# Value products from two-byte operands in a fused cross-attention and FFN kernel

## Chip, cores and metric

The kernel runs on one core of a Trainium2 chip. The metric is the device time of one execution in microseconds (us). A core has five engines with queues of their own: PE (TensorE, matrix products), ACT (ScalarE), DVE (VectorE), POOL (GpSimd) and SP (SyncE, which here issues the DMAs).

## The reference

For each of 32 batch elements ("batches" below) x, the keys' source (side) and the grid's source (ctx) are 256 x 256. With 16 heads of 64 columns:

```python
z = layernorm(x)
q = z @ Wq.T + bq
k = concat(side @ Wk.T + bk, ctx @ Wgk.T + bgk)        # 512 keys
v = concat(side @ Wv.T + bv, ctx @ Wgv.T + bgv)
att = softmax(where(mask, -inf, q k^T / 8) on the first 256 keys, plain on the other 256)
y = x + (att @ v, heads joined) @ Wo.T + bo
out = y + ffn(layernorm(y))                            # fp8-rounded 256 x 256 product, bf16 bias
```

All of attention is float32. The kernel keeps that precision by splitting a float32 number into a high part in the reduced form fp32r and a low rest, and by adding the products of the parts.

## The kernel before, in words

One program with a queue of instructions per engine. The order on every queue is written out by hand: a prologue, a first batch, a function `batch` that a loop runs for batches 1 to 30, a last batch and a tail. Semaphores tie the queues together. A batch is worked through in four groups of four heads (n = 0 to 3); a group's projections run ahead of its heads, group 0 of the next batch at the end of this one.

Scores. `chunk` (L906) computes on PE a projection of 256 columns for all rows into one of six PSUM banks: kinds q, k0, k1, v0, v1 per group, `wo0_prev` and `wo1_prev` (the output projection of the batch before, in float32), `zt_next` and `ff_prev`. `run_chunk` (L950; its products at L893) issues 12 matmuls for a chunk. Keys go through ACT (`copy_keys`, L1193) into the ring `kv_out` of four buffers, values through DVE, which adds the bias (`copy_values`, L1592); POOL then makes the parts, `kv_hi_of` (L699, a copy to fp32r) and `kv_lo_of` (L705, source minus that copy). `scores` (L984, products at L1009) computes a pair of heads for a tile of 128 queries into two banks.

Softmax of a tile of 128 queries x 512 keys: DVE adds the mask and takes the smallest (`mins`, L1666; scores are kept negated), ACT takes the exponential and its sum (`exps`, L1208) and scales the sum by 2^-14 (`sscale`, L1216), DVE inverts it (`recip`, L1674), ACT writes the probability times 2^14 in fp16 (`his16`, L1225), and DVE writes what fp16 left over, in fp16 too (`los16`, L1681), which frees the score bank. So a probability stands in `p16` as a high and a low fp16 part.

Outputs. SP issues a DMA transpose of these two parts (`turns`, L483) into `pt16`, both with four slots, one for each of two heads and two query tiles. Then the transposed tile is **widened**: `convs` on ACT for query tile 0 (L1241) and on POOL for tile 1 (L713) multiplies 128 x 1024 fp16 numbers by 2^-14 and writes them as fp32r into `pt`. `outputs` (L1026) computes for a head, per block of 128 keys, two matmuls of 256 columns: the stationary operand is 64 columns of values' high part beside 64 of their low part (`v_hl`), the moving operand once the high and once the low part of the probabilities. Rows 0 to 63 of the result hold the products with the high part of the values, rows 64 to 127 those with the low part. ACT copies the lower half out (`o_los`, L1233), DVE adds the two (`o_adds`, L1695) into `o_t`.

A transpose waits until the widening of the same slot, a pair of heads earlier, has read it. The widening waits for the outputs of the pair before (`o_full`), since `pt` has one buffer per head of a pair. `outputs` waits for both widenings (`conv_done`), for the value parts (`kv_ready`) and for `o_adds` of the head two before it.

```python
for kt in range(KT):
    for part in range(2):
        last = mm(ps_o[:, h % 2, 0:S], v_hl[:, n % 2, kt, i, :], pt[:, h % 2, part, kt, :],
                  start=(kt == 0 and part == 0), stop=(kt == KT - 1 and part == 1))
```

Of the kernel before, what the change touches and what calls it, by code (L numbers as in the profile page):

```python
# [34 lines left out]
P = 128  # L35
B, S, D, H = 32, 256, 256, 16
DK = 64
# [9 lines left out]
TURNING = 2 * QT  # L47
POOL_WIDENS = ()
# [47 lines left out]
}  # L96
SCORE_BANK = {
# [100 lines left out]
def xattn_ffn_kernel(nc, x, side_t, ctx_t, mask, wq_t, bq, wk_t, bk, wgk_t, bgk, wv_t, bv, wgv_t, bgv,  # L198
                     wo_t, bo, ffn_w, s_in, s_k, ffn_bias, out):
    with ExitStack() as ctx:  # L200
# [53 lines left out]
        v_hl = sb("v_hl", [P, 2, KT, GH, 2 * DK], F32R)  # L254
# [3 lines left out]
        pt = sb("pt", [P, 2, 2, KT, S], F32R)  # L258
# [7 lines left out]
        pt16 = sb("pt16", [P, TURNING, 2 * KT, P], F16)  # L266
# [20 lines left out]
        conv_done = {e: sem(f"conv_done_{e}") for e in ("act", "pool")}  # L287
# [103 lines left out]
        def slot(h, t):  # L391

            return 2 * t + h % 2

        def widened(h, t):

            return (pt[:, h % 2, :, :, t * P:(t + 1) * P].rearrange("p a k s -> p (a k) s"),
                    pt16[:, slot(h, t), :, :])
# [7 lines left out]
        def _(sp):  # L406
# [68 lines left out]
            def turns(c, h, t):  # L475
# [7 lines left out]
                sp.dma_start_transpose(pt16[:, slot(h, t), :, :],  # L483
# [26 lines left out]
            load_weight("gv", 1)  # L510
            load_const(bo_rows[:], row(bo, D), rows_loaded)
# [3 lines left out]
            turns(p, 16, 0)  # L515
            turns(p, 17, 0)
# [27 lines left out]
            turns(f, 6, 0)
            turns(f, 7, 0)
            turns(f, 6, 1)
            turns(f, 7, 1)
            turns(f, 8, 0)
            turns(f, 9, 0)
            load_mask(f, 6)  # L550
            turns(f, 8, 1)
            turns(f, 9, 1)
# [1507 lines left out]
```

## Time and profile before

| | |
|---|---|
| median of 3 runs | 2559.98 us (2559.11 to 2560.72) |
| the profiled execution | 2556.95 us |
| its span, first to last instruction | 2555.2 us |
| mean granted TensorE clock | 0.981 |
| busy share PE, DVE, ACT, POOL | 89%, 87%, 94%, 76% |
| DMA engines, mean busy share | 67.2% |

The profile shows one execution. A busy time is the union of an engine's instructions; PE's matmuls are pipelined, so one lasts longer than the distance to the next. PEld is TensorE's weight load. "Releaser" is what ended an engine's idle time. In the table of groups a row reads: line, engine, operation, output <- inputs, shape, count | busy us, mean ns of one | idle us just before them and who ended it. The name `pt` there stands for `pt` and `pt16` alike, and `p` for `p16`, since buffer numbers are left out.

### The profile page before, as it was taken

How to read it: one execution, taken by the hardware profiler on the slowest of the kernel's cores; microseconds unless marked ns; L12 is line 12 of the kernel's file. 1: busy time of each engine (PE TensorE's matmuls, PEld its weight loads, DVE VectorE, ACT ScalarE, POOL GpSimd, SP SyncE). 2: the span in 40 equal slices, each digit the busy share in tenths (PEclk: the TensorE clock that was granted, in tenths of full speed). 3: DMA queues.
4: the chain of work that ended last, by engine and by line, in shares of the span. 5: the costliest groups of instructions: out<-in, count | busy, mean ns of one | idle time of the engine just before them, and what ended most of it. 6: DMA issues, size and time to landing. Idle time of an engine off the chain costs nothing.

```text
span 2555.2 us, 66293 instructions
## 1 busy us (share of the span) xinstructions
PE 2264.4 (89%) x16128; PEld 1929.4 (76%) x16128; DVE 2233.1 (87%) x5280; ACT 2399.7 (94%) x5456; POOL 1935.6 (76%) x2050
## 2 busy tenths in 40 slices
PE   5798988989998899988989888999989899988995
PEld 5677877777777777777778777787777787777774
DVE  7889888989888998888988889888889888898886
ACT  6999999999999999999999999999999999999995
POOL 4687777877778877778877778777788777787774
PEclk8999999999999999999999999999999999999998
DMA  6776666676666666666666666766666666667674
GB/s 177 137 136 137 134 139 138 138 142 134 136 135 138 138 140 133 138 133 141 134 137 133 140 139 133 143 129 138 132 142 135 139 134 134 137 132 143 131 128 89
DMA packets 1178192, 347.95 MB, mean 136 GB/s; under 512 B 1106992, under 2 KB 1176624, under 8 KB 1178160
## 3 DMA queue, kind: packets, MB, share of 16 engines
q1 hardware_dynamic: 1178160, 347.59, 67.2%
q8 instruction: 13, 0.21, 0.0%
q14 instruction: 19, 0.16, 0.0%
HBM read 66.40 MB, written 8.39 MB: 29 GB/s over the span
## 4 chain that ended last, share of the span: by engine, by line
PE 35%; ACT 19%; issue 15%; DVE 14%; DMA 9%; SPq 8%; ACTq 1%; DVEq 0%; POOL 0%; POOLq 0%
PE ps_work L893 11%; PE ps_work L977 9%; PE ps_work L1009 7%; PE ps_o L1026 7%; ACT ps_work L1208 7%; DMA pt<-p 5%; SPq L483 5%; DVE p L1681 4%; ACT p L1225 4%; DVE ps_work L1666 4%; DMA x_sb<-x_dram 3%; ACT pt L1241 3%; ACT kv_out L1193 2%; SPq L434 2%; DVE kv_out L1592 1%
## 5 line engine op out<-in xcount | busy, mean ns | idle before, releaser
L713 POOL TENSOR_SCALAR pt<-pt 128x1024 fp32r<-128x1024 f16 x512 | 547.4, 1069 | 344.3 <-DMA pt<-p 305.1
L1681 DVE SCALAR_TENSOR_TENSOR p<-ps_work,recips,p 128x512 f16<-128x512 f32 x1024 | 750.5, 743 | 39.6 <-ACT p L1225 37.9
L1225 ACT ACTIVATE p<-ps_work,recips 128x512 f16<-128x512 f32 x1024 | 671.5, 686 | 41.9 <-DVE recips L1674 28.1
L1208 ACT ACTIVATE ps_work<-ps_work,neg_max 128x512 f32<-128x512 f32 x1024 | 678.7, 664 | 25.9 <-DVE neg_max L1666 17.3
L1666 DVE CUSTOM_DVE_ANT_1 ps_work<-ps_work,mask_sb 128x512 f32<-128x512 f32 x896 | 605.7, 702 | 61.9 <-PE ps_work L1009 53.2
L1026 PE MATMUL ps_o<-pt,v_hl 128*128 128x256 f32 x4096 | 592.8, 291 | 66.9 <-ACT pt L1241 30.9
L1026 PEld LDWEIGHTS ps_o<-pt,v_hl 128*128 128x128 f32 x4096 | 528.1, 193 | 127.7 <-issue 110.7
L1241 ACT ACTIVATE pt<-pt 128x1024 fp32r<-128x1024 f16 x512 | 538.3, 1061 | 25.4 <-DMA pt<-p 17.4
L1009 PE MATMUL ps_work<-k_hi,q_hi 64*128 64x512 f32 x1024 | 257.3, 498 | 143.3 <-DVE p L1681 122.6
L705 POOL TENSOR_TENSOR k_lo<-kv_out,k_hi 128x512 fp32r<-128x512 f32 x256 | 339.0, 1324 | 16.1
L705 POOL TENSOR_TENSOR v_hl<-kv_out,v_hl 128x512 fp32r<-128x512 f32 x256 | 329.7, 1288 | 15.7
L1009 PEld LDWEIGHTS ps_work<-k_hi,q_hi 64*128 64x128 f32 x1024 | 98.8, 187 | 243.2 <-DVE p L1681 134.7
L699 POOL TENSOR_SCALAR k_hi<-kv_out 128x512 fp32r<-128x512 f32 x256 | 164.5, 643 | 93.5 <-ACT kv_out L1193 88.5
L977 PE MATMUL ps_work<-wo_sb,o_t 128*128 128x256 f32 x992 | 230.5, 385 | 1.8
L1695 DVE TENSOR_TENSOR o_t<-ps_o,o_lo 64x256 f32<-64x256 f32 x480 | 199.4, 415 | 36.7 <-ACT o_lo L1233 24.7
L1193 ACT ACTIVATE kv_out<-ps_work,qk_bias 128x256 f32<-128x256 f32 x512 | 215.8, 481 | 9.7 <-PE ps_work L893 8.9
L977 PEld LDWEIGHTS ps_work<-wo_sb,o_t 128*128 128x128 f32 x992 | 183.4, 190 | 48.6 <-issue 26.1
L1208 ACT ACTIVATION_READ_ACCUMULATOR ps_work<-ps_work,neg_max 128x1 f32 x1024 | 212.6, 208 | 0.0
L699 POOL TENSOR_SCALAR v_hl<-kv_out 128x512 fp32r<-128x512 f32 x256 | 158.9, 621 | 70.7 <-DVE kv_out L1592 55.7
L1009 PE MATMUL ps_work<-k_hi,q_lo 64*128 64x512 f32 x1024 | 207.9, 399 | 0.0
L1009 PE MATMUL ps_work<-k_lo,q_hi 64*128 64x512 f32 x1024 | 207.6, 397 | 0.0
L1233 ACT COPY o_lo<-ps_o 64x256 f32<-64x256 f32 x512 | 185.3, 368 | 13.7 <-PE ps_o L1026 2.8
(120 smaller groups left out, 5613.2 us busy)
## 6 DMA issues: line engine op xcount, KB each, us to landing
mask_sb<-mask_dram SPq DMA_DIRECT2D x256, 128.0 KB, 2.5
pt<-p SPq DMA_TRANSPOSE x1024, 3.1
x_sb<-x_dram SPq DMA_DIRECT2D x32, 256.0 KB, 3.0
side_raw<-side_t_dram SPq DMA_DIRECT2D x32, 256.0 KB, 3.0
scr_b<-ctx_t_dram SPq DMA_DIRECT2D x32, 256.0 KB, 3.1
out_dram<-y SPq DMA_DIRECT2D x31, 256.0 KB, 2.3
wo_sb<-wo_t_dram SPq DMA_DIRECT2D x1, 1024.0 KB, 6.2
z<-xq SPq DMA_TRANSPOSE x64, 2.4
```

Source lines behind the costliest of these rows:

```text
L699: nc.gpsimd.tensor_scalar(hi, src, 1.0, 0.0, ALU.mult, ALU.add).then_inc(kv_hi_part, 1)
L705: nc.gpsimd.tensor_tensor(lo, src, hi.bitcast(F32), ALU.subtract).then_inc(kv_ready, 1)
L713: nc.gpsimd.tensor_scalar(dst, src, 1.0 / P_SCALE, 1.0, ALU.mult, ALU.mult).then_inc(conv_done["pool"], 1)
L893: last = mm(dst, a(t), c(t), start=(n == 1), stop=(n == 3 * DT))
L977: last = mm(dst, o_t[:, p, tile], wo_sb[:, p, :], start=(p == 0), stop=(p == H // 2 - 1))
L1009: last = mm(ps_work[:, banks[e], :], q[own, n % 2, a, rows], k[own, n % 2, a, :], start=(i == 0), stop=(i == 2))
L1026: last = mm(ps_o[:, h % 2, 0:S], v_hl[:, n % 2, kt, i, :], pt[:, h % 2, part, kt, :], start=(kt == 0 and part == 0), stop=(kt == KT - 1 an ...
L1208: nc.scalar.activation(s, s, ACT.Exp, bias=neg_max[:, h % HEADS, t:t + 1], scale=-1.0, accum_out=sums[:, h % HEADS, t:t + 1]).then_inc(exp ...
L1225: nc.scalar.activation(p16[:, slot(h, t), 0, :], ps_work[:, SCORE_BANK[h % H // 2, t, h % 2], :], ACT.Copy, scale=recips[:, h % HEADS, t:t ...
L1241: nc.scalar.activation(dst, src, ACT.Copy, scale=1.0 / P_SCALE).then_inc(conv_done["act"], 1)
L1666: V.tensor_tensor_reduce(out=s, in0=s, in1=mask_sb[:, row::MASK_ROWS - row, :], scale=MASK_STEP, scalar=SCORE_LIMIT, op0=ALU.add, op1=ALU.min,
L1681: V.scalar_tensor_tensor(out=p16[:, slot(h, t), 1, :], in0=ps_work[:, SCORE_BANK[h % H // 2, t, h % 2], :], scalar=recips[:, h % HEADS, t: ...
```

## The change

The transposed fp16 probabilities go into the value products as they are; `convs` and the fp32r buffer `pt` are gone. The values are held as **three bf16 parts** and a block of zeros, 4 x 64 columns per head (`v_parts`). A block of 128 keys now takes three matmuls: parts 0 and 1 with the high probabilities, parts 0 and 1 with the low ones, part 2 beside the zeros with the high ones. The factor 2^-14 moves to `o_los` and `o_adds`.

The parts come about in five steps in place of three: DVE's `copy_values` as before, ACT's `v_first` (cast to bf16), POOL's `kv_hi_of` (the source minus part 0, in place in `kv_out`), POOL's `v_second` (cast to bf16), POOL's `kv_lo_of` (the rest, bf16). The zeros are written once.

`p16` and `pt16` have twice as many slots. A transpose waits for the outputs of the head two pairs before. All the orders written out by hand are new, and so are the tables that give each chunk and each score tile its PSUM bank; PE computes the scores of the next batch's second pair before the loop's end, and `outputs` of heads 14 and 15 come before the loop's end. `scores` also waits for fewer semaphores where one covers another. The diff without the lists of orders and banks:

```diff
-TURNING = 2 * QT
-POOL_WIDENS = ()
+TURNING = 4 * QT
...
+    def turned(self, h):
+        return 16 * (H // 4 * self.b + h // 4)
...
-        v_hl = sb("v_hl", [P, 2, KT, GH, 2 * DK], F32R)
+        v_parts = sb("v_parts", [P, 2, KT, GH, 4 * DK], BF16)
-        pt = sb("pt", [P, 2, 2, KT, S], F32R)
-        pt16 = sb("pt16", [P, TURNING, 2 * KT, P], F16)
+        pt16 = sb("pt16", [P, 2, QT, 2, 2, KT, P], F16)
...
         def slot(h, t):
-            return 2 * t + h % 2
+            return h // 2 % 2 * 2 * QT + 2 * t + h % 2
...
+        def v_columns(kind, n, part):
+            i = int(kind[1])
+            v = v_parts[:, n % 2, 2 * i:2 * i + 2, :, :].rearrange("p k h d -> p (k h) d")
+            return v[:, :, part * DK:(part + 1) * DK]
...
             def turns(c, h, t):
-                if some(c.head(h) - 1):
-                    by = widener(h - 2, t)
-                    wait_apart(sp, "sp", conv_done[by], c.widened(by, h - 2, t))
+                if some(c.pair(h) - 1):
+                    wait_apart(sp, "sp", o_full[h % 2], c.pair(h) - 1)
                 wait_apart(sp, "sp", lo16_done, c.tile(h, t) + 1)
...
+            nc.gpsimd.memset(v_parts[:, :, :, :, 3 * DK:4 * DK].rearrange("p a k h d -> p (a k h) d"), 0.0).then_inc(v_zeros, 1)
...
             def kv_hi_of(c, kind, n):
...
+                else:
+                    v = v_source(c, kind, n)
+                    pool.wait_ge(v_first_done, c.through((kind, n), V_KINDS))
+                    nc.gpsimd.tensor_tensor(v, v, v_columns(kind, n, 0), ALU.subtract).then_inc(kv_hi_part, 1)
+
+            def v_second(c, kind, n):
+                if (kind, n) in c.chunks:
+                    wait_apart(pool, "pool", kv_hi_part, c.through((kind, n), KV))
+                    nc.gpsimd.tensor_scalar(v_columns(kind, n, 1), v_source(c, kind, n), 1.0, 0.0,
+                                            ALU.mult, ALU.add).then_inc(v_second_done, 1)
...
+                    pool.wait_ge(v_second_done, c.through((kind, n), V_KINDS))
+                    nc.gpsimd.tensor_tensor(v_columns(kind, n, 2), v_source(c, kind, n), v_columns(kind, n, 1),
+                                            ALU.subtract).then_inc(kv_ready, 1)
...
-            def convs(c, h, t):
-                if c.has_head(h) and widener(h, t) == "pool":
...
-                    nc.gpsimd.tensor_scalar(dst, src, 1.0 / P_SCALE, 1.0, ALU.mult, ALU.mult).then_inc(conv_done["pool"], 1)
...
             def outputs(c, h):
...
-                for by in ("pool", "act"):
-                    if by in (widener(h, 0), widener(h, 1)):
-                        pe.wait_ge(conv_done[by], c.widened(by, h, QT - 1))
+                for t in range(QT):
+                    pe.wait_ge(p16_turned[slot(h, t)], c.turned(h) + 16)
+                n_done = 0
                 for kt in range(KT):
-                    for part in range(2):
-                        last = mm(ps_o[:, h % 2, 0:S], v_hl[:, n % 2, kt, i, :], pt[:, h % 2, part, kt, :],
-                                  start=(kt == 0 and part == 0), stop=(kt == KT - 1 and part == 1))
+                    for v_cols, part in ((slice(0, P), 0), (slice(0, P), 1), (slice(P, 2 * P), 0)):
+                        n_done += 1
+                        last = mm(ps_o[:, h % 2, 0:S], v_parts[:, n % 2, kt, i, v_cols],
+                                  pt16[:, h // 2 % 2, :, h % 2, part, kt, :],
+                                  start=(n_done == 1), stop=(n_done == 3 * KT))
...
-                    nc.scalar.copy(o_lo[:, h % 2, :], ps_o[DK:P, h % 2, 0:S]).then_inc(olo_done[h % 2], 1)
-            def convs(c, h, t):
...
-                    nc.scalar.activation(dst, src, ACT.Copy, scale=1.0 / P_SCALE).then_inc(conv_done["act"], 1)
+                    nc.scalar.activation(o_lo[:, h % 2, :], ps_o[DK:P, h % 2, 0:S], ACT.Copy,
+                                         scale=1.0 / P_SCALE).then_inc(olo_done[h % 2], 1)
+            def v_first(c, kind, n):
+                if (kind, n) in c.chunks:
+                    act.wait_ge(chunk_free[BANK[kind, n]], c.through((kind, n)))
+                    nc.scalar.copy(v_columns(kind, n, 0), v_source(c, kind, n)).then_inc(v_first_done, 1)
...
-                    V.tensor_tensor(dst, ps_o[0:DK, e, 0:S], o_lo[:, e, :], ALU.add).then_inc(o_done[e], 1)
+                    V.scalar_tensor_tensor(out=dst, in0=ps_o[0:DK, e, 0:S], scalar=1.0 / P_SCALE,
+                                           in1=o_lo[:, e, :], op0=ALU.mult, op1=ALU.add).then_inc(o_done[e], 1)
```

The order of the instructions at two places. First PE, in the loop, at the scores of heads 12 and 13 and the outputs of head 8. Before:

```order
L1009 MATMUL ps_work<-k_hi,q_hi 128x512 [waits lo16_done]
L1009 MATMUL ps_work<-k_hi,q_hi 128x512
L1009 MATMUL ps_work<-k_hi,q_lo 128x512 x2
L1009 MATMUL ps_work<-k_lo,q_hi 128x512 x2
L1018 REGISTER_ALU
L1026 MATMUL ps_o<-pt,v_hl 128x256 [waits conv_done_pool,conv_done_act,o_done0,kv_ready]
L1026 MATMUL ps_o<-pt,v_hl 128x256 x7
```

After the change:

```order
L1007 MATMUL ps_work<-k_hi,q_hi 128x512 [waits chunk_free0,lo16_done]
L1007 MATMUL ps_work<-k_hi,q_hi 128x512
L1007 MATMUL ps_work<-k_hi,q_lo 128x512 x2
L1007 MATMUL ps_work<-k_lo,q_hi 128x512 x2
L1016 REGISTER_ALU
L1022 ISA [waits o_done0,kv_ready]
L1027 MATMUL ps_o<-pt16,v_parts 128x256 [waits p16_turned2,p16_turned0]
L1027 MATMUL ps_o<-pt16,v_parts 128x256 x11
```

Eight matmuls become twelve, and PE's first one waits for the two transposes themselves in place of the two widenings. Both tiles of these scores now stand ahead of the outputs; before, one did.

Second POOL, in the loop, where the value parts of groups 1 and 2 are made. Before:

```order
L699 TENSOR_SCALAR v_hl<-kv_out 128x8x64 [waits chunk_free3]
L704 REGISTER_ALU
L705 TENSOR_TENSOR v_hl<-kv_out,v_hl 128x8x64 [waits kv_hi_part]
L382 ISA
L699 TENSOR_SCALAR k_hi<-kv_out 128x512 [waits chunk_free1]
L704 REGISTER_ALU
L705 TENSOR_TENSOR k_lo<-kv_out,k_hi 128x512 [waits kv_hi_part]
L382 ISA [waits o_full0]
L713 TENSOR_SCALAR pt<-pt16 128x8x128 [waits p16_turned2]
```

After the change:

```order
L704 TENSOR_TENSOR kv_out<-kv_out,v_parts 128x512 [waits v_first_done]
L703 REGISTER_ALU
L704 TENSOR_TENSOR kv_out<-kv_out,v_parts 128x512 [waits v_first_done]
L374 REGISTER_ALU
L709 TENSOR_SCALAR v_parts<-kv_out 128x8x64 [waits kv_hi_part]
L374 REGISTER_ALU
L709 TENSOR_SCALAR v_parts<-kv_out 128x8x64 [waits kv_hi_part]
L721 TENSOR_TENSOR v_parts<-kv_out,v_parts 128x8x64 [waits v_second_done]
```

The widening is gone from POOL; the parts of a value chunk take three instructions in place of two, and the chunks v1 of group 1 and v0 of group 2 are worked on by turns: both first subtractions, both copies, then the last subtraction of the first of them, which releases head 4.

## Rows read from the trace of the kernel before

**Rows 1.** The page, part 1: busy us, share of the span, instructions.

```profile
PE 2264.4 (89%) x16128; PEld 1929.4 (76%) x16128; DVE 2233.1 (87%) x5280; ACT 2399.7 (94%) x5456; POOL 1935.6 (76%) x2050
```

**Rows 2.** Line L980, FFN matmuls of two batches: ns min/median/max, starts in us.

```profile
L980 PEld LDWEIGHTS ps_work<-ffn_q,z x4: 95/98/98, 177.7 to 178.0; 128*128 128x128 bf16 x4
L980 PE MATMUL ps_work<-ffn_q,z x4: 272/272/283, 177.7 to 178.1; 128*128 128x256 bf16 x4
...
L980 PE MATMUL ps_work<-ffn_q,z x4: 393/418/418, 2436.1 to 2436.8; 128*128 128x256 bf16 x4
```

**Rows 3.** Windows, one stretch of 29 batches; columns in the first line.

```profile
core 0: us, PE busy (x) PEld busy (x) DVE busy (x) ACT busy (x) POOL busy (x), PEclk, DMA share, GB/s
...
177.70:2436.10 2258.40, 2040.74 (x14618) 1738.95 (x14616) 2004.04 (x4757) 2163.95 (x4932) 1758.50 (x1858) 0.99 0.67 137
```

**Rows 4.** Chain of waits, 1127 to 1152 us: start, us, engine, tile and line.

```profile
1127.33 0.96 PE ps_work L1009 x6
...
1132.77 3.71 PE ps_work L977 x16
1136.49 1.42 PE ps_work L893 x12
1137.91 0.94 PE ps_o L1026 x8
1138.85 1.60 PE ps_work L1009 x12
...
1151.41 0.98 PE ps_work L1009 x6
```

**Rows 5.** Groups by line: the widenings, and the output matmuls with their weight loads.

```profile
L1026 PE MATMUL ps_o<-pt,v_hl 128*128 128x256 f32 x4096 | 592.8, 291 | 66.9 <-ACT pt L1241 30.9 <-DVE o_t L1695 28.9 <-POOL pt L713 5.5
L713 POOL TENSOR_SCALAR pt<-pt 128x1024 fp32r<-128x1024 f16 x512 | 547.4, 1069 | 344.3 <-DMA pt<-p 305.1 <-PE ps_o L1026 9.3 <-PE ps_work L980 5.0
L1241 ACT ACTIVATE pt<-pt 128x1024 fp32r<-128x1024 f16 x512 | 538.3, 1061 | 25.4 <-DMA pt<-p 17.4 <-PE ps_o L1026 7.9
L1026 PEld LDWEIGHTS ps_o<-pt,v_hl 128*128 128x128 f32 x4096 | 528.1, 193 | 127.7 <-issue 110.7 <-DVE o_t L1695 14.6 <-POOL v_hl L705 1.3
```

**Rows 6.** Groups by line, ACT: a scaled activation and a cast of 128x512.

```profile
L1225 ACT ACTIVATE p<-ps_work,recips 128x512 f16<-128x512 f32 x1024 | 671.5, 686 | 41.9 <-DVE recips L1674 28.1 <-DMA pt<-p 6.5
...
L1177 ACT CAST zt_hi<-ps_work 128x512 fp32r<-128x512 f32 x32 | 18.8, 586 | 11.2 <-PE ps_work L956 10.4
```

**Rows 7.** Groups by line, POOL: the two parts of a value chunk.

```profile
L705 POOL TENSOR_TENSOR v_hl<-kv_out,v_hl 128x512 fp32r<-128x512 f32 x256 | 329.7, 1288 | 15.7
...
L699 POOL TENSOR_SCALAR v_hl<-kv_out 128x512 fp32r<-128x512 f32 x256 | 158.9, 621 | 70.7 <-DVE kv_out L1592 55.7
```

**Rows 8.** Timeline of POOL in the prologue; in brackets the idle time before.

```profile
4.94 0.19 POOL L645 TENSOR_SCALAR var_eps<-mv 128x2 f32<-128x2 f32 x1 [3.43 <-DVE mv L1575]
```

**Rows 9.** Groups by line, DVE: output sums, value chunks, a three-operand form.

```profile
L1695 DVE TENSOR_TENSOR o_t<-ps_o,o_lo 64x256 f32<-64x256 f32 x480 | 199.4, 415 | 36.7 <-ACT o_lo L1233 24.7
...
L1592 DVE TENSOR_TENSOR kv_out<-ps_work,v_bias 128x512 f32<-128x512 f32 x256 | 173.6, 678 | 3.8 <-PE ps_work L893 2.3
...
L1565 DVE SCALAR_TENSOR_TENSOR q_lo<-ps_work,qk_bias,q_hi 128x256 fp32r<-128x256 f32 x256 | 111.4, 476 | 7.3 <-ACT q_hi L1179 6.6
```

**Rows 10.** Timeline of PE, the four FFN matmuls of a batch: start, us.

```profile
720.90 0.61 PE L980 MATMUL ps_work<-ffn_q,z 128*128 128x256 bf16 x4
```

**Rows 11.** Waits: engine, tile, line <- waited for: us in total, times, longest.

```profile
PE ps_work L1009 <- DVE p L1681: 122.6, 159, 1.3
DVE recips L1674 <- ACT sums L1216: 114.4, 161, 2.0
...
SPq L383 <- ACT pt L1241: 368.9, 195, 6.4
```

**Rows 12.** The page, part 6: DMA issues and median us to landing.

```profile
pt<-p SPq DMA_TRANSPOSE x1024, 3.1
```

More of the change, by code:

```diff
@@ L549, in _ @@
             turns(f, 9, 0)
[L550 removed]
+            load_side(f)
             turns(f, 8, 1)
@@ L990, in scores @@
                 needed = [("q", n), ("k0", n)] if a == 0 else [("k1", n)]
+                banks = [SCORE_BANK[h % H // 2, t, e] for e in range(2)]
+                waited = [bank for bank, users in zip(banks, after) for user in users
+                          if user is None or isinstance(user[0], str)]
                 if t == 0:
@@ L994, in scores @@
                         if ready[0] == "q":
-                            pe.wait_ge(chunk_free[BANK[ready]], through(ready))
+                            if BANK[ready] not in waited:
+                                pe.wait_ge(chunk_free[BANK[ready]], through(ready))
                         else:
                             pe.wait_ge(kv_ready, through(ready, KV))
-                banks = [SCORE_BANK[h % H // 2, t, e] for e in range(2)]
+                tiles = [u for users in after for u in users if u is not None and not isinstance(u[0], str)]
+                if tiles:
+                    tile_free(c, *max(tiles, key=lambda u: (u[0] // 2, u[1], u[0] % 2)))
                 for bank, users in zip(banks, after):
                     for user in users:
-                        if user is not None and not isinstance(user[0], str):
-                            tile_free(c, *user)
-                        elif some(c.so_far(user, bank)):
+                        if (user is None or isinstance(user[0], str)) and some(c.so_far(user, bank)):
                             pe.wait_ge(chunk_free[bank], c.so_far(user, bank))
@@ L1044, in _ @@
+            scores(p, 18, 1, after=((("k1", 0),), (("v1", 0),)))
+            chunk(f, "k0", 1, after=(1, 1))
+            chunk(f, "q", 1, after=(0, 0))
+            chunk(f, "k1", 1)
+            scores(f, 4, 0, after=((("k0", 1),), ((3, 0),)))
+            scores(f, 4, 1, after=(((2, 1),), ((2, 0),)))
             outputs(f, 0)
-            chunk(f, "k1", 1, after=(2, 0))
-            scores(f, 4, 0, after=(((3, 0),), (("q", 1),)))
-            scores(f, 4, 1, after=((("k1", 1),), ((0, 1),)))
@@ L1057, in _ @@
             chunk(f, "v0", 2)
-            chunk(f, "k1", 2)
-            scores(f, 8, 0, after=(((7, 0),), (("v1", 1),)))
-            scores(f, 8, 1, after=(((6, 0),), ((6, 1),)))
+            chunk(f, "k1", 2, after=(6, 0))
+            scores(f, 8, 0, after=((("v0", 2),), (("v1", 1),)))
+            scores(f, 8, 1, after=(((6, 1),), ((7, 0),)))
+            chunk(f, "v1", 2)
+            chunk(f, "q", 3, after=(7, 1))
             outputs(f, 4)
-            chunk(f, "v1", 2)
+            chunk(f, "k0", 3)
@@ new lines, in _ @@
+            chunk(f, "v1", 0, after=(15, 1))
+            outputs(f, 14)
+            outputs(f, 15)
+            scores(f, 18, 0, after=(((16, 1),), ((17, 0),)))
+            scores(f, 18, 1, after=((("k1", 0), (14, 1),), (("v1", 0), (15, 1),)))
+            def batch(c):
+                chunk(c, "k0", 1, after=(1, 1))
+                chunk(c, "q", 1, after=(0, 0))
+                chunk(c, "wo0_prev", 0)
+                chunk(c, "k1", 1)
+                scores(c, 4, 0, after=((("wo0_prev", 0), (1, 1),), ((3, 0),)))
+                scores(c, 4, 1, after=(((2, 1),), ((2, 0),)))
+                chunk(c, "wo1_prev", 0)
+                chunk(c, "q", 2, after=(3, 1))
+                chunk(c, "v0", 1, after=(0, 0))
@@ L1117, in batch @@
+                scores(c, 8, 0, after=((("v0", 2),), (("v1", 1),)))
+                scores(c, 8, 1, after=(((6, 1),), ((7, 0),)))
+                chunk(c, "v1", 2)
+                chunk(c, "q", 3, after=(7, 1))
                 outputs(c, 4)
-                scores(c, 8, 1, after=(((6, 0),), ((6, 1),)))
-                chunk(c, "v1", 2)
+                chunk(c, "k0", 3)
                 outputs(c, 5)
-                chunk(c, "q", 3, after=(7, 1))
-                chunk(c, "k0", 3, after=(8, 0))
@@ L1130, in batch @@
+                chunk(c, "zt_next", 0)
+                scores(c, 12, 0, after=(((11, 0),), ((10, 0),)))
+                scores(c, 12, 1, after=(((10, 1),), (("v1", 3),)))
                 outputs(c, 8)
[L1131 to L1132 removed]
+                chunk(c, "ff_prev", 0, after=(11, 1))
                 outputs(c, 9)
[L1134 to L1135 removed]
@@ L1148, in batch @@
-                scores(c, 16, 1, after=(((15, 0),), ((15, 1),)))
                 outputs(c, 13)
-                chunk(c, "v1", 0, after=(14, 1))
+                chunk(c, "k1", 0, after=(14, 1))
+                chunk(c, "v1", 0, after=(15, 1))
+                outputs(c, 14)
+                outputs(c, 15)
+                scores(c, 18, 0, after=(((16, 1),), ((17, 0),)))
+                scores(c, 18, 1, after=((("k1", 0), (14, 1),), (("v1", 0), (15, 1),)))
             pe.wait_ge(wo_loaded, 16)
```

885 lines of the change are left out of this document (416 added, 469 removed), and 18 rows, old and new, of tables (BANK, SCORE_BANK).

## Prediction, made before the changed kernel ran

> **What bounds the kernel now.** I read the page's busy shares first [rows 1], then cut the span into whole batches, because the loop repeats and the edges do not. The four FFN matmuls come once per batch, at 177.7 us in the first batch of the loop and at 2436.1 us 29 batches later [rows 2]: (2436.1 - 177.7) / 29 = 77.88 us per batch. The window over these 29 batches [rows 3] gives, divided by 29, the busy time per batch: **ACT 74.6 us, PE 70.4, DVE 69.1, POOL 60.6**. ACT is busy for 95.8% of the batch, so it is the bound: 3.3 us per batch are left to it. The granted clock of TensorE is 0.99 over this window, so its durations are those of the upper level, and I leave them there. Two more things are to be seen. First, PE's 70.4 overstates its work: a matmul of the FFN lasts 272 ns [rows 2], but the next one starts earlier. So I count steps instead, by pieces of the chain in which PE ran without a wait [rows 4]: a projection chunk 1.42 us for 12 matmuls (118 ns from one to the next), the scores of one pair of heads and one query tile 0.80, the outputs of one head 0.94 for 8 matmuls, an output projection 3.71. A batch has 20 chunks (28.4), 16 score tiles (12.8), 16 heads (15.0), two output projections (7.4), and some 1 us of transposes and FFN: **64.6 us** of issue, so PE stands for 13.3 us of a batch. Second, rows 4 run from 1127.33 to 1152.39 us, 25 us with nothing but PE on the chain. PE is no idle engine there, even while ACT bounds the mean.
>
> **What goes.** All widenings: 512 on ACT, mean 1061 ns, and 512 on POOL, 1069 ns, 538.3 and 547.4 us [rows 5]. Over 32 batches that is 16.8 us of ACT and 17.1 us of POOL per batch. With them goes their wait for the transposes, 305.1 us on POOL [rows 5], which cost nothing there because POOL has 17 us per batch to spare.
>
> **What is added on ACT.** Eight copies per batch that make the first bf16 part of a value chunk. The nearest row, a plain cast of 128x512, is 586 ns [rows 6]: 4.7 us. The 16 copies of the lower half of an output become a scaled activation. Between nothing and what such a form costs in the rows of 128x512 (686 ns for the scaled one against 586 for the cast [rows 6]) that is 0 to 1.6 us; I take 0.5, since the scale here is a constant and not a column. ACT becomes 74.6 - 16.8 + 4.7 + 0.5 = **63.0 us**.
>
> **On POOL.** The first part of a value chunk was a one-input copy of 621 ns; now a subtraction stands there, like the one of 1288 ns, and a second copy of 621 comes in [rows 7]; the last subtraction stays. Eight chunks: 8 x (1.288 - 0.621 + 0.621) = 10.3 us. POOL: 60.6 - 17.1 + 10.3 = **53.8 us**. The clearing of the zero columns is done once, in the prologue, where POOL waits 3.43 us for the first moments [rows 8]; without that cover it costs a few microseconds once.
>
> **On DVE.** The 16 output sums per batch get a multiplication. For 128x256 a three-operand form takes 476 ns, for this half-height tile the plain sum takes 415 [rows 9], so the difference is 0 to 61 ns, 0 to 1.0 us per batch; I take 0.5. DVE: **69.6 us**.
>
> **On PE.** A head now takes 12 matmuls in place of 8, as the rows of the order show. The FFN matmuls are bf16 with the same 256 columns: four in 0.61 us with one lasting 272 ns, so (0.61 - 0.27) / 3 = 112 ns from one to the next [rows 2, 10]. A head then costs 12 x 0.112 = 1.34 us, 0.40 more, or 6.4 us per batch. If the 2-byte forms gave no faster pace than fp32r's 118 ns it would be 1.42, 7.7 us per batch. I take the bf16 row, since it has the same shape and the same width of element: PE **71.0 us**, with 72.3 as the other end. The Trainium skill ("TensorE: Matmul & The Clock Gate", Back-to-back issue gap) puts a warm matmul at N/2.4 + 2.5 ns, 109 ns for 256 columns; by that, as an estimate, PE would be at 70.4 us and the time some 18 us lower than my sum.
>
> **Queues.** SP issues as many transposes as before, and the DMA share is 0.67 [rows 3], so a batch of 75 us asks for about 0.69. SP stood 368.9 us waiting for ACT's widenings [rows 11]; now it waits for outputs two pairs back. PE now waits itself for transposes that land after 3.1 us [rows 12], but there are twice as many fp16 buffers, so I cost this at nothing. Without that cover each of 16 heads could stand up to 3 us, which is one way to the slow side.
>
> **The sum.** The bound moves from ACT at 74.6 to PE at 71.0, with DVE 1.4 us behind it. ACT, alone at the top, was busy for 95.8% of a batch; PE with a near equal beside it will do a little worse, I say 94.3%: 71.0 / 0.943 = **75.3 us per batch**, 4.3 us of waits. That is 2.6 less than 77.88, for 30 loop batches and about as much for the first and the last: 32 x 2.6 = 83 us. The prologue and the end I leave as they are; the last widening leaves the end, a microsecond. The profiled execution has 2556.95 us, its span 2555.2 and 1.75 around it; the sum gives 2556.95 - 83 = 2474. The median of the runs shown, 2559.98, is 3 us above that execution, so the forecast is 2477, say **2475**.
>
> **Rivals.**
> (a) PE does not bind. Judged by its weight loads PE has room: they are busy for 1738.95 / 29 = 60.0 us per batch [rows 3]; those of the outputs, 528.1 / 32 = 16.5 [rows 5], become 16 x 12 x 98 ns [rows 2] = 18.8, so PE would stand at 62.3, and DVE at 69.6 would be the bound. At ACT's 95.8% that is 72.7 us per batch, 32 x 5.2 = 166 less: **2394**. Against it speaks that matmuls start every 112 ns with loads of 98 ns and every 118 with loads of 193 [rows 2, 4, 5], so the loads hardly set the pace. Chance 0.17. The Trainium skill ("Perfetto Trace Analysis", Identifying the Most-Contended Engine) judges TensorE in this way, by the busy share of LDWEIGHTS and not of matmuls.
> (b) PE becomes the bound and its waits hardly shrink, so that most of the gain is eaten: 76.6 to 77.7 us per batch, **2520** to 2555. By the page's own measure PE would be busy for 70.4 + 6.4 = 76.8 of 77.9 us, which speaks for it; that this measure counts the drain of every burst speaks against it. Chance 0.16. Within 0.2%, which is about what a measurement of this kernel can tell from no change: 0.04.
> (c) Slower. PE's 13.3 us of waits are not ACT's load but the length of the loops through PSUM: PE waits 122.6 us on DVE's last step on a score bank [rows 11], and only 30.9 and 5.5 us directly on widenings [rows 5]. On top comes a longer value chain: where it was a sum of 678 ns, a copy of 621 and a subtraction of 1288, it is sum 678, cast 586, subtraction 1288, copy 621, subtraction 1288, or 4.46 us in place of 2.59 [rows 6, 7, 9], and in the order another chunk's subtraction and copy (1.9 us) stand inside it on POOL. PE reaches head 4 some 8.6 us after the chunk that closes its values (a head, four chunks and two score tiles), so little is to spare, and what queues before the sum on DVE or before the cast on ACT comes on top. Break-even is where PE waits 77.9 - 71.0 = 6.9 us per batch; at 8.9, two thirds of today's, the batch is 79.9 us, 32 x 2.0 = 64 us more: **2624**. Against it: PE waits for DVE, DVE for ACT (114.4 us for the sums [rows 11]), and ACT was the one without slack; it now has 12 us. Chance 0.15.
>
> **How the numbers follow.** My case (2415 to 2510) gets 0.48, (a) 0.17, (b) 0.16, no change 0.04, (c) 0.15. Faster by over 0.2%: 0.48 + 0.17 + 0.16 = 0.81; same 0.04; slower 0.15. The range runs from (a), 2390, through (b), and into the milder part of (c), to 2590; fp32r's pace (1.3 us per batch, 42 us) lies in it. About 0.08 is left out below and 0.10 above.
>
> **What would show it.** Right: casts on ACT near 0.59 us and no widening rows; 12 output matmuls in 1.3 to 1.4 us; per batch ACT busy 62 to 64 us, POOL near 54, DVE near 70, PE's issue near 71, and the chain mostly on PE. The prediction is wrong if the batch stays over 77, if PE waits for value parts or transposes for more than 3 us per batch, if a matmul of bf16 with fp16 takes over 118 ns, or if DVE's output sums take over 476 ns.

## The result, and the profile after

The changed kernel takes 2496.22 us (median of 4 runs, 2494.72 to 2498.2), the kernel before, run beside it on the same chip, 2560.35 us. The ratio is **0.975, 95% interval 0.9733 to 0.9766**: 64 us less, where the forecast of 2475 meant 85. The profiled execution has 2496.71 us and a span of 2494.9, against 2556.95 and 2555.2 before.

First the page: part 1 (busy us, share of the span, instructions), then the shares of the chain that ended last.

```profile
PE 2357.9 (95%) x18176; PEld 2003.8 (80%) x18176; DVE 2216.9 (89%) x5280; ACT 2083.5 (84%) x5200; POOL 1669.7 (67%) x1795
...
PE 30%; DVE 28%; issue 18%; ACT 13%; POOL 4%; SPq 3%; DMA 2%; DVEq 1%; ACTq 1%; POOLq 0%
```

ACT fell from 94% to 84% [rows 1] and PE rose to 95%, as forecast. But the chain does not lie mostly on PE: DVE has nearly as much of it. This is the first sign that something in the account is off.

The window over 28 whole batches of the changed kernel, from one group of FFN matmuls to another (columns as in rows 3):

```profile
244.70:2373.50 2128.80, 2052.09 (x15907) 1746.30 (x15905) 1921.08 (x4594) 1812.57 (x4537) 1461.05 (x1569) 1.00 0.69 140
```

2128.80 / 28 = **76.03 us per batch**; 75.3 was forecast. Cut in the same way, from 255.7 to 2436.1 us, the kernel before has 2180.40 / 28 = 77.87. Of the 60.3 us that the span lost, 28 x 1.84 = 51.6 lie here, 11.0 ahead of the window (it begins at 244.7 in place of 255.7 us), and 2.3 were given back behind it. The granted clock of TensorE, which the forecast passed over, differs too: it is 1.00 over the changed kernel's window and 0.99 before. Of the 28 batches before, 15 have 1.00 and last 77.29 us in the mean; the other 13 hold stretches at the lower level (1.2 GHz), have 0.95 to 0.98 and last 78.55. One of each kind (columns as in rows 3):

```profile
1341.40:1418.90 77.50, 69.74 (x507) 59.39 (x505) 68.72 (x164) 74.61 (x172) 60.56 (x65) 1.00 0.68 137
...
1575.80:1654.90 79.10, 72.01 (x506) 61.61 (x504) 69.72 (x165) 74.86 (x171) 60.77 (x65) 0.95 0.67 135
```

So some 13 x 1.26 = 16 of the 51.6 us go with the clock, and 28 x (77.29 - 76.03) = 35 with the rest (an estimate). No run separates which came first, the longer batch or the lower clock. The executions of the kernel before show the same: 2556.34 us at a mean clock of 0.983, 2571.53 at 0.971; the changed kernel has 0.992.

Per batch the engines are busy for: PE 73.3 (70.4 before), DVE 68.6 (69.1), ACT 64.7 (74.6), POOL 52.2 (60.6).

The groups by line of the changed kernel that price the change (columns as in rows 5):

```profile
L1027 PE MATMUL ps_o<-pt,v_parts 128*128 128x256 f16 x6144 | 742.8, 273 | 12.5 <-DMA pt<-p 8.3 <-issue 0.4
L1027 PEld LDWEIGHTS ps_o<-pt,v_parts 128*128 128x128 bf16 x6144 | 571.4, 98 | 161.7 <-issue 66.6 <-DVE o_t L1690 26.5
L1243 ACT CAST v_parts<-kv_out 128x512 bf16<-128x512 f32 x256 | 158.0, 618 | 34.8 <-DVE kv_out L1587 34.8
L1237 ACT ACTIVATE o_lo<-ps_o 64x256 f32<-64x256 f32 x512 | 195.3, 382 | 61.8 <-PE ps_o L1027 47.8
L704 POOL TENSOR_TENSOR kv_out<-kv_out,v_parts 128x512 f32<-128x512 f32 x256 | 306.0, 1195 | 206.5 <-ACT v_parts L1243 200.1
L709 POOL TENSOR_SCALAR v_parts<-kv_out 128x512 bf16<-128x512 f32 x256 | 158.5, 624 | 18.7 <-POOL kv_out L704 18.7
L1690 DVE SCALAR_TENSOR_TENSOR o_t<-ps_o,o_lo 64x256 f32<-64x256 f32 x480 | 197.5, 411 | 30.7 <-ACT o_lo L1237 21.4
L1574 DVE TENSOR_SCALAR z<-y,mv,rstd 128x256 bf16<-128x256 f32 x64 | 37.7, 627 | 1.2 <-POOL rstd L651 1.2
```

Most prices are as forecast: 618 ns for the cast (586 taken from rows 6), 14 ns more for the scaled output copy, nothing more for DVE's sum (411 ns, 415 before [rows 9]). PE waits 8.3 us in all for transposes. Two heads' outputs, 24 matmuls, take 2.79 us, so (2.79 - 0.27) / 23 = 110 ns from one to the next. In the waits of the changed kernel (columns as in rows 11), what stands out is not PE's:

```profile
ACT ps_work L1212 <- DVE neg_max L1661: 176.5, 223, 2.2
DVE recips L1669 <- ACT sums L1220: 90.8, 160, 1.1
ACT p L1229 <- DVE recips L1669: 59.1, 135, 1.4
DVE p L1676 <- ACT p L1229: 57.5, 128, 0.9
PE ps_work L1007 <- DVE p L1676: 27.8, 65, 5.7
```

ACT waits for DVE 176.5 us at the exponentials (17.3 before), DVE for ACT at the sums and the probabilities (148.3 us together, 152.3 before), and PE, which waited 122.6 us for DVE's last step on a score bank [rows 11], now waits 27.8.

### The profile page after: what moved, and what is told of

Same layout as the page of the kernel before. It is cut to its first block, busy times and chain, and to the rows that moved or that the text cites. A ratio compares the mean times of both kernels' runs of the same rounds, so it can differ in the third digit from the quotient of the medians.

```text
span 2494.9 us, 67005 instructions
## 1 busy us (share of the span) xinstructions
PE 2357.9 (95%) x18176; PEld 2003.8 (80%) x18176; DVE 2216.9 (89%) x5280; ACT 2083.5 (84%) x5200; POOL 1669.7 (67%) x1795
## 4 chain that ended last, share of the span: by engine, by line
PE 30%; DVE 28%; issue 18%; ACT 13%; POOL 4%; SPq 3%; DMA 2%; DVEq 1%; ACTq 1%; POOLq 0%
PE ps_work L887 10%; PE ps_work L1007 9%; DVE ps_work L1661 8%; PE ps_o L1027 7%; DVE p L1676 7%; ACT ps_work L1212 6%; PE ps_work L971 3%; SPq L478 2%; DVE kv_out L1587 2%; POOL scr_b L739 2%; ACT p L1229 2%; DVE q_lo L1560 2%; ACT q_hi L1183 2%; DVE o_t L1690 2%; DMA pt<-p 2%
## 5 line engine op out<-in xcount | busy, mean ns | idle before, releaser
L1212 ACT ACTIVATE ps_work<-ps_work,neg_max 128x512 f32<-128x512 f32 x1024 | 676.7, 661 | 178.9 <-DVE neg_max L1661 176.5
L1676 DVE SCALAR_TENSOR_TENSOR p<-ps_work,recips,p 128x512 f16<-128x512 f32 x1024 | 736.0, 741 | 57.8 <-ACT p L1229 57.5
L1027 PE MATMUL ps_o<-pt,v_parts 128*128 128x256 f16 x6144 | 742.8, 273 | 12.5 <-DMA pt<-p 8.3
L1027 PEld LDWEIGHTS ps_o<-pt,v_parts 128*128 128x128 bf16 x6144 | 571.4, 98 | 161.7 <-issue 66.6
L704 POOL TENSOR_TENSOR kv_out<-kv_out,v_parts 128x512 f32<-128x512 f32 x256 | 306.0, 1195 | 206.5 <-ACT v_parts L1243 200.1
L700 POOL TENSOR_SCALAR k_hi<-kv_out 128x512 fp32r<-128x512 f32 x256 | 191.5, 748 | 331.8 <-ACT kv_out L1197 327.4
L1007 PE MATMUL ps_work<-k_hi,q_hi 64*128 64x512 f32 x1024 | 239.4, 458 | 78.6 <-DVE p L1676 27.8
L721 POOL TENSOR_TENSOR v_parts<-kv_out,v_parts 128x512 bf16<-128x512 f32 x256 | 298.1, 1165 | 8.2
L1237 ACT ACTIVATE o_lo<-ps_o 64x256 f32<-64x256 f32 x512 | 195.3, 382 | 61.8 <-PE ps_o L1027 47.8
L1690 DVE SCALAR_TENSOR_TENSOR o_t<-ps_o,o_lo 64x256 f32<-64x256 f32 x480 | 197.5, 411 | 30.7 <-ACT o_lo L1237 21.4
L1243 ACT CAST v_parts<-kv_out 128x512 bf16<-128x512 f32 x256 | 158.0, 618 | 34.8 <-DVE kv_out L1587 34.8
L1587 DVE TENSOR_TENSOR kv_out<-ps_work,v_bias 128x512 f32<-128x512 f32 x256 | 173.0, 676 | 0.5 <-PE ps_work L887 0.5
```

Of the source, the lines that this page charges most:

```text
L704: nc.gpsimd.tensor_tensor(v, v, v_columns(kind, n, 0), ALU.subtract).then_inc(kv_hi_part, 1)
L721: nc.gpsimd.tensor_tensor(v_columns(kind, n, 2), v_source(c, kind, n), v_columns(kind, n, 1), ALU.subtract).then_inc(kv_ready, 1)
L1007: last = mm(ps_work[:, banks[e], :], q[own, n % 2, a, rows], k[own, n % 2, a, :], start=(i == 0), stop=(i == 2))
L1027: last = mm(ps_o[:, h % 2, 0:S], v_parts[:, n % 2, kt, i, v_cols], pt16[:, h // 2 % 2, :, h % 2, part, kt, :], start=(n_done == 1), stop=( ...
L1212: nc.scalar.activation(s, s, ACT.Exp, bias=neg_max[:, h % HEADS, t:t + 1], scale=-1.0, accum_out=sums[:, h % HEADS, t:t + 1]).then_inc(exp ...
L1676: V.scalar_tensor_tensor(out=p16[:, slot(h, t), 1, :], in0=ps_work[:, SCORE_BANK[h % H // 2, t, h % 2], :], scalar=recips[:, h % HEADS, t: ...
```

## Experiments

Ratios are to the kernel before, run beside each on the same chip; its medians there were 2561.62 (E1 to E4), 2565.72 (E5 to E8), 2564.51 (E9 to E11) and 2564.61 us (E12), beside 2560.35 with the changed kernel. So a difference of medians from two of these groups carries up to some 5 us that no edit made.

**The kernel before, the two halves of the argument (E1 to E3).** T is the prediction's account, R1 holds that loops through PSUM and not loads set the time, R2 that the orders and buffers do. E1 takes the load off ACT: its widening covers 128 of 1024 columns (the buffer is cleared once at the start).

```diff
-nc.scalar.activation(dst, src, ACT.Copy, scale=1.0 / P_SCALE)
+nc.scalar.activation(dst[:, 0:1, :], src[:, 0:1, :], ACT.Copy, scale=1.0 / P_SCALE)
```

> The kernel before, whose widening on ScalarE treats 128 of the 1024 columns of a tile (the other seven eighths of the query tile 0 in pt stay zero). Theory (the account by engines): ScalarE falls by 16 x (1.06 - 0.3) = 12 us per batch to about 62, TensorE stays at 64.6 us of issue, VectorE at 69.1 becomes the top at 93 to 96%: 72.1 to 74.5 us per batch, 2370 to 2450 us. Rival 1 (loops through PSUM set the time, ScalarE's load does not): less than 1 us per batch, over 2525 us. Rival 2 (the new order and the doubled buffers made the gain): the order is the old one, so no change, 2550 to 2565 us.

E2 gives PE 12 fp32r matmuls per head, the low part of the probabilities being multiplied twice; E3 has both edits.

```diff
-for part in range(2):
+for j, part in enumerate((0, 1, 1)):
```

> The kernel before with 12 matmuls per head in place of 8 (the product with the low probabilities is added twice). Theory: TensorE gets 16 x 4 x 0.118 = 7.6 us per batch, 72.2 of issue beside ScalarE at 74.6; at the least the heads in the 25 us in which TensorE works without a wait (5 of 16) lengthen the batch, 2.4 us, and at most half of all does, 4 us: 2635 to 2690 us. Rival 1 (TensorE's matmuls lie beside the loops): within 30 us of the kernel before, 2560 to 2590 us.

> The kernel before with both edits: ScalarE's widening cut to one eighth, and 12 matmuls per head. This is the change's shift of load without its order, its buffers or its value parts. Theory: ScalarE 62, VectorE 69.1, TensorE 72.2 us per batch, so TensorE bounds as in the changed kernel; an order not made for it may cost 1 to 2 us per batch: 76 to 78 us, 2500 to 2565 us. Rival 2 (order and buffers made the gain): no better than the kernel before, 2560 us or more.

Measured: E1 2482.57 us, 0.9687 (0.9668 to 0.9705); E2 2611.08, 1.0188 (1.017 to 1.0206); E3 2584.14, 1.0083 (1.0066 to 1.01). T missed all three: E1 and E2 lie between its ranges and R1's, and E3 lies above T's range and in R2's, though R2 had no gain for E1. ACT's load did bind before: relieving it alone gives 79 us, though 352 us of its work went. The four matmuls cost 50 us beside a loaded ACT and 102 beside a relieved one (E3 against E1), both less than the 242 us of issue that 2048 matmuls at fp32r's 118 ns [rows 4] are. In the old form and order, then, the trade of ACT's work for PE's loses 23 us. There the bound did move to PE: 82% of E3's chain lies on it. (The mean clock is 0.988 to 0.994 in the three and 0.975 to 0.981 in the kernel before beside them, so each difference to it holds some microseconds that go with the clock; E3 against E1 hardly does.) The changed kernel is 88 us faster than E3: its 2-byte operands (the output matmuls' busy time is 742.8 us, 826.0 in E3), its buffers, its orders and POOL without widenings bring this together; the runs separate only the buffers (E10).

**Changed kernel with 8 matmuls (E4).** If PE's issue sets the time, fewer matmuls must show. The product with the third value part is left out.

```diff
-for v_cols, part in ((slice(0, P), 0), (slice(0, P), 1), (slice(P, 2 * P), 0)):
+for v_cols, part in ((slice(0, P), 0), (slice(0, P), 1)):
```

> The changed kernel without the third product of a block of keys (bf16 part 2 of the values is left out): 8 matmuls per head. Theory: TensorE falls by 16 x 4 x 0.112 = 7.2 us per batch, from 72 to 64.7 of issue; VectorE at 68.6 is next, at 93 to 96% of a batch of 71.5 to 74 us: 2355 to 2435 us. Rival 1: TensorE's matmuls lie beside the loops through PSUM: within 15 us of the changed kernel, 2480 to 2500 us.

Measured: 2519.36 us, 0.9833 (0.9816 to 0.9849): **23 us slower** than with 12, outside both. Part 1 of its page:

```profile
PE 2182.8 (87%) x16128; PEld 1798.1 (71%) x16128; DVE 2246.7 (89%) x5280; ACT 2079.2 (83%) x5200; POOL 1670.4 (66%) x1795
```

And its scaling of y to z, from the groups by line (two instructions per batch):

```profile
L1574 DVE TENSOR_SCALAR z<-y,mv,rstd 128x256 bf16<-128x256 f32 x64 | 66.5, 1079 | 1.2 <-POOL rstd L651 1.2
```

PE did 175 us less, and DVE 29.8 more with the same instructions: 28.8 of it is z, 1079 ns each in place of 627. The timelines (start, us) show why. DVE and POOL around z in the changed kernel:

```profile
1121.95 1.19 DVE L1574 TENSOR_SCALAR z<-y,mv,rstd 128x256 bf16<-128x256 f32 x2
...
1121.24 1.42 POOL L686 TENSOR_TENSOR xbo<-x_sb,bo_rows 128x256 f32<-128x256 f32 x2
1123.14 1.16 POOL L704 TENSOR_TENSOR kv_out<-kv_out,v_parts 128x512 f32<-128x512 f32 x1 [0.47 <-ACT v_parts L1243]
```

The same place in E4:

```profile
1130.46 2.12 DVE L1574 TENSOR_SCALAR z<-y,mv,rstd 128x256 bf16<-128x256 f32 x2
...
1129.76 1.43 POOL L686 TENSOR_TENSOR xbo<-x_sb,bo_rows 128x256 f32<-128x256 f32 x2
1131.27 1.16 POOL L704 TENSOR_TENSOR kv_out<-kv_out,v_parts 128x512 f32<-128x512 f32 x1
```

In both, the first z is held until POOL's xbo is through. In the changed kernel POOL then waits 0.47 us for a cast, and the second z slips in; in E4 the subtraction follows at once (its cast is done by then) and the second z ends only after it.

**Clearing z's place (E5, E6).** On POOL, xbo and the subtraction go behind the work that waits for z, with 12 and with 8 matmuls. D: DVE's stream sets the time, T: PE's issue does.

```diff
-copy_x(c)
-kv_hi_of(c, "v0", 1)
 scale_quant_in(c)
+copy_x(c)
+kv_hi_of(c, "v0", 1)
```

> The changed kernel with GpSimd's two x + bo additions and the first value subtraction moved behind the scaling of z, so that VectorE's two z instructions (mean 627 ns, 37.7 us in all) meet no GpSimd work. New theory D (VectorE's own stream, its busy time and its waits for ScalarE, sets the time of the changed kernel, and TensorE has slack): the z fall to about 400 ns each, 64 x 0.22 = 14 us less, time 2478 to 2486. Theory T (TensorE's issue sets it, as predicted): no change, 2493 to 2499.

> The kernel with 8 matmuls per head (third product and the value part it needs left out, 2519.4 us) with the same move on GpSimd. Its z took a mean of 1079 ns, since the second waited for GpSimd's subtraction. Theory D: z back to about 400 ns, 64 x 0.68 = 43 us less, time 2470 to 2482, about that of the 12-matmul kernel with the same move, since TensorE's work does not count. Theory T (TensorE binds, and the 8-matmul kernel lost by something else, which the move does not touch): 2510 to 2525; if the move does free it, TensorE's 8 matmuls should then show and bring it under 2435.

Measured: E5 2512.05 us, 0.9792 (0.9775 to 0.9809); E6 2504.34, 0.9758 (0.9741 to 0.9775). z fell to 405 and 406 ns, so the cause of its length is shown. But E5 is slower than the changed kernel, by 11 us by the ratios (16 by the medians). DVE's busy time fell by 11.7 us and its idle time rose by 25.5, 22.0 of it one new wait: xbo is now late, x's load follows it, and the moments of x wait for the load (25.5 us in E5, 3.5 in the changed kernel). Neither D nor T gave these numbers. With z out of the way of POOL in both, 8 matmuls in place of 12 bring 7.7 us: PE's issue is worth little here.

**DVE relieved (E7, E9).** The value copies out of PSUM take a quarter of their columns, with 12 and with 8 matmuls.

```diff
-V.tensor_tensor(kv_out[:, c.turn((kind, n)), :].rearrange("p (k c) -> p k c", c=GW),
-                ps_work[:, bank, :].rearrange("p (k c) -> p k c", c=GW), bias,
+V.tensor_tensor(kv_out[:, c.turn((kind, n)), :].rearrange("p (k c) -> p k c", c=GW)[:, :, 0:64],
+                ps_work[:, bank, :].rearrange("p (k c) -> p k c", c=GW)[:, :, 0:64], bias[:, :, 0:64],
```

> The changed kernel with VectorE's value copies (128x512 out of PSUM, 676 ns, 8 per batch) cut to a quarter of their columns: three quarters of the value columns, with their bias, are left out. Some 0.4 us less of VectorE's time each, 256 x 0.4 = 102 us in all, no TensorE work changes. Theory D: faster by most of it, until TensorE's issue of some 72 us per batch binds: 2390 to 2440. Theory T: 2480 to 2500.

After it, F held that there are two floors, PE's busy time plus its least idle time and the same for DVE; L that neither is a floor, since the orders leave loops over several engines.

> Both cuts on the changed kernel: 8 matmuls per head (third product and the value part it needs left out; alone 2519 us, 23 slower) and VectorE's value copies at a quarter of their columns (three quarters of the value columns left out; alone 2461 us). Theory F (two floors at nearly one height: TensorE's modelled busy time plus 115 to 137 us, and VectorE's busy time plus 263 to 298 us; the later one sets the time): here TensorE's floor falls to some 2290 and VectorE's to 2119 + 263 to 298, up to 40 more if z meets GpSimd again: 2385 to 2455, so here the same 8 matmuls bring 5 to 75 us where they cost 23 before. Theory L (neither floor; the fixed orders leave a loop of waits over several engines that sets the time, and cuts only shift it): 2455 to 2490, nothing gained by fewer matmuls.

Measured: E7 2460.79 us, 0.9587 (0.9567 to 0.9607), 35 less than the changed kernel by the medians (42 by the ratios) for 98 us of DVE's work, between D's range and T's and in neither; E9 2441.56, 0.952 (0.9492 to 0.9548), 19 less again (17 by the ratios) for 173 us of PE's. Where DVE is relieved, the 8 matmuls do bring something, against L. E9 lies in F's range, but DVE idles 323.9 us there, more than F's 263 to 298.

**Values as two fp16 parts (E8, E11).** A version of my own: values scaled by 256 and split into two fp16 parts, 8 matmuls per head, one copy and one subtraction less per chunk on POOL. E11 also moves x's scaling (`normalise_x`) from DVE to POOL.

```diff
-v_parts = sb("v_parts", [P, 2, KT, GH, 4 * DK], BF16)
+v_parts = sb("v_parts", [P, 2, KT, GH, 2 * DK], F16)
...
-W_SCALE = {"q": SCORE_SCALE / MASK_STEP}
+W_SCALE = {"q": SCORE_SCALE / MASK_STEP, "v": V_SCALE, "gv": V_SCALE}
```

> A version of the changed kernel with values as two fp16 parts (scaled by 256 in the weights and the bias, taken back in the output factors) in place of three bf16 parts and zeros: 8 matmuls per head, the fourth of the value chain's steps (one 624 ns copy) and one of its subtractions gone from GpSimd (256 x 1.79 = 458 us less), same order lists otherwise. Theory D: TensorE's relief gives nothing; what VectorE's instructions wait for GpSimd may fall by some tens of us: 2440 to 2500. Theory T: 32 batches x 4.3 us less of issue or more: 2355 to 2420.

> The version with two fp16 value parts (2471.8 us) with the scaling of x's rows (2 instructions per batch, 995 ns each, 61 us in all) moved from VectorE to GpSimd, which is 49% busy there. Theory F: VectorE's floor falls to 2131 + 263 to 298: 2396 to 2432, unless GpSimd's value chain, which is now 1.5 us later once a batch, takes some back: up to 2450. Theory L: 2455 to 2490.

Measured: E8 2471.81 us, 0.9632 (0.9616 to 0.9649); E11 2460.71, **0.9596 (0.9572 to 0.962)**, faster than both kernels. E8 lies in D's range; POOL went to 49% and DVE's work fell to 2192.0 us. E11 broke F and lies in L's range: DVE's busy time fell by a further 51.4 us, and only 11 of them came out (9 by the ratios). DVE's waits for ACT grew instead, for the scaled probabilities from 57.5 to 86.0 us and for the sums from 99.2 to 109.5.

**One fp16 buffer (E10).**

```diff
-pt16 = sb("pt16", [P, 2, QT, 2, 2, KT, P], F16)
+pt16 = sb("pt16", [P, 1, QT, 2, 2, KT, P], F16)
...
-wait_apart(sp, "sp", o_full[h % 2], c.pair(h) - 1)
+wait_apart(sp, "sp", o_full[h % 2], c.pair(h))
```

> The changed kernel with one fp16 buffer in place of two, so that a head's transposes wait for the outputs of the pair before. The prediction counted the transposes' wait at nothing because of the second buffer. Theory F: SyncE's queue and then TensorE wait for this loop (two transposes of 1.3 us, 3.3 us to landing, 1.5 us of outputs for each head of a pair, on top of the place of the outputs in the order), 1 to 6 us per batch: 2525 to 2690. If the buffers do nothing: 2490 to 2500.

Measured: 3227.46 us, 1.2578 (1.2541 to 1.2616), far beyond what I expected. The largest waits of PE in it (it idles 702.3 us in all, so the two count much of the same time):

```profile
PEld ps_o L1027 <- issue: 699.4, 317, 6.5
PE ps_o L1027 <- DMA pt<-p: 602.2, 250, 6.3
```

From one group of FFN matmuls to another a batch takes (3172.8 - 302.0) / 29 = 99.0 us, 12.4 for each pair of heads. Four transposes, each 1.4 us after the last (five in 7.16 us in the changed kernel), 3.1 to landing and 2.8 of outputs, one after the other, are 11.5: by this sum, which no run takes apart, the loop has little overlap left. The clock adds to it: its mean is 0.925 here, and after a wait of 4.1 us a head's 12 matmuls took 2.63 us at 0.52 (the lower level) in place of 1.47. I had priced it per head, as if the two heads of a pair could run their loops side by side; SyncE's queue and TensorE's order take them in one row. The second buffer is what makes the transposes' wait cost next to nothing.

**16 matmuls (E12).** E: 12 matmuls is the point at which PE comes level with the rest; S: PE has room.

```diff
-for v_cols, part in ((slice(0, P), 0), (slice(0, P), 1), (slice(P, 2 * P), 0)):
+for v_cols, part in ((slice(0, P), 0), (slice(0, P), 1), (slice(P, 2 * P), 0), (slice(P, 2 * P), 1)):
```

> The changed kernel with a fourth product (second and zero columns of the values times the low half of the probabilities; nearly nothing is added to the sum): 16 matmuls per head, 2048 more in all. From 12 to 8 matmuls brought no gain (+23 us). Edge theory E (12 matmuls is the point at which TensorE, 95% busy in every 12-matmul kernel so far, comes level with the rest, so that only more of them costs): modelled busy time 2358 + 2048 x 0.085 = 2532, plus idle 115 to 152: 2648 to 2685, or 2725 if each costs its 112 ns of issue. Slack theory S (TensorE has room, and the orders of the other engines set the time): 2490 to 2600.

Measured: 2595.93 us, 1.0119 (1.0102 to 1.0136), in S's range. Part 1 of its page and the shares of its chain:

```profile
PE 2534.3 (98%) x20224; PEld 2204.4 (85%) x20224; DVE 2228.0 (86%) x5280; ACT 2098.3 (81%) x5200; POOL 1653.2 (64%) x1795
...
PE 84%; ACT 6%; DVE 3%; issue 3%; POOL 2%; SPq 1%; DMA 1%; ACTq 0%; DVEq 0%; POOLq 0%
```

This is what a PE-bound version of this kernel looks like: 84% of the chain on PE and 60.3 us idle. So S is right that PE had room at 12 matmuls, and at 16 that room is used up. PE's busy time rose by 176.4 us, the span by 99.7; the difference, 77 us, was room that PE had in the changed kernel. The waits between DVE and ACT are nearly those of the changed kernel: ACT waits 185.4 us for DVE at the exponentials, DVE 84.1 and 66.1 for ACT.

## Why the prediction was right, and where it was not

The direction and the range held, and the size was 64 us in place of 85. None of the four signs that I had named for being wrong came, and yet the mechanism failed; of the signs for being right, the chain mostly on PE did not come (30%), and ACT at 64.7 us was just outside.

- **ACT bounds the kernel before**: E1 shows that its load binds, as 79 us came off with it; that only 79 of 352 came says that the others stand close behind.
- **What goes and what is added**: POOL at 52.2 us (53.8 forecast), DVE 68.6 (69.6), ACT 64.7 (63.0). On ACT the widenings' row was too large a term: 16.8 us per batch by the sum of its durations, but the busy time fell by 9.9 with 4.9 of casts and 0.2 of longer output copies added, so they had taken some 15.0. I read this as instructions that overlap at their ends, which the sum of a row counts twice; no run isolates it, but E1 fits: its 512 widenings are shorter by 750 ns, 384 us by the row, and ACT's busy time fell by 352.
- **PE's issue**: forecast 71.0 us with 112 ns per output matmul. Pieces of the chain without a wait give 1.43 per chunk, 0.83 per score tile, 1.33 to 1.43 per head, 3.65 per output projection, with 1 for the rest 71.5 to 73 us. The Trainium skill ("TensorE: Matmul & The Clock Gate", Back-to-back issue gap) gives 109 ns for an isolated warm matmul of 256 columns, and the trace agrees with 110.
- **"The bound moves from ACT at 74.6 to PE at 71.0"**: this is the step that failed. PE's work is as large as I said or a little larger, and its waits are, by issue, the 3 to 4.5 us that 76.03 leaves beside it, near the 4.3 assumed; yet PE did not set the time. E4 and E6 take a third of its output matmuls away for +23 and -8 us, and E12 shows 77 us of room. By E12's idle time a kernel bound by PE alone would end near 2357.9 + 60.3 + 1.8 = 2420 us (an estimate, and one that hangs on the order: E3 has 82% of its chain on PE and 136.0 us idle). What took PE's place is not isolated. The chain (DVE 28%, ACT 13%) and E7 point to DVE and ACT taking turns on the scores in fixed orders (maxima, exponentials, sums, reciprocals, probabilities), with PE close behind; that is argued. The waits between the two do not tell it, as they are as long in E12, which PE binds. DVE was at 90% of the batch and counted by me as "1.4 us behind" PE; its waits for ACT, 4.6 us per batch at the same few places, were not in the sum.
- **The clock, put at nothing**: I read 0.99 as durations "of the upper level" and left them. It hid the 13 batches with stretches at the lower level, and the changed kernel has none in its window. Per batch 2.6 us were forecast, 1.84 came, and 1.26 of that at equal clock (the estimate above). That the total came as near as 64 us is to that extent luck.
- **Rival (a)** said that PE does not bind, which held. It took DVE with ACT's share of waiting for the new bound, 2394, and DVE is idle not 4% but 10% of a batch. The Trainium skill ("Perfetto Trace Analysis", Identifying the Most-Contended Engine) judges TensorE's headroom by its share of peak FLOP/s and the busy share of its weight loads. The loads are 80% busy in the changed kernel, where PE had room, but 85% in E12, below DVE's 86%, where 84% of the chain is PE's. There, PE's busy share of 98% told the bound and the loads' share did not.
- **Rivals (b) and (c)** did not come. With old operands, order and buffers the same trade is E3, 23 us slower.
- **Transposes at nothing, output sums at little, zeros hidden**: the first two held, the first only because of the second buffer (E10); the third held too: clearing the zeros took 1.81 us, and POOL still waited 1.79 for the first moments behind it.

What stays open: how the 76.03 us divide between DVE, ACT and the orders between them, and what the clock alone is worth. Cuts on DVE give back 35 of 98 us (E7), 78 of 131 with 8 matmuls (E9 against E4), 11 of 51 (E11), so neither a fixed idle time of DVE nor of PE describes them. Less work on ACT in the changed kernel was not tried, nor were its orders changed apart from E5, E6 and E11.

## What to carry to other kernels

An engine at 95% with a second one at 89% need not be the bound: price the second one with its waits, and look at whose instructions make up the chain. Waits alone do not name the bound: those between DVE and ACT were as long in a version that PE bound. A cheap way to learn whether an engine binds is to change its work alone in both directions; here 12 to 8 matmuls and 12 to 16 gave +23 and +100 us, and no busy share had said so. Cut the window into single batches and read the clock of each: a mean of 0.99 hid 13 slower ones of 28. When an engine's work is moved in a hand-ordered kernel, count which instructions now meet in time on DVE and POOL, since they can give the gain back.

## What the runs showed of the hardware

A DVE instruction with both ends in SBUF, the scaling of y to z, was held while POOL worked. The same z (128x256, f32 to bf16) took 405 ns with POOL out of the way (E5), 627 in the changed kernel and 1079 in E4, and DVE's busy share hides this as work. The scaling of x by the same line took 408 ns for the four left on DVE in E11 and a mean of 969 in the changed kernel, which may be the same; no run isolates it. The Trainium skill ("SBUF — State Buffer", SBUF: two separate sides) says that the two engines share a pair of SBUF ports as an exclusive lock, for GpSimd's operations and those of VectorE that run in a two-port mode or read two SBUF inputs, and that whoever starts later is blocked for the whole instruction of the other. The two timelines agree, with the second z ending only after POOL's subtraction. Weight loads of 128x128 took 98 ns in bf16 and 190 in fp32r (E2), and matmuls with bf16 weights start every 110 ns, with fp32r every 118 [rows 4]: half the load time bought 8 ns.
